# A third PSUM bank for a broadcast and its scan, logits in a shared bank, and a later place for the experts' output products

**Trace summary.** The page is one execution under the profiler, slowest core; times in us unless marked ns, Lnnn a source line. Parts: engine busy times, 40 slices in busy tenths (PEclk is TensorE's granted clock), DMA queues, the critical chain, the costliest instruction groups (busy, mean ns, idle before and its releaser), DMA issues.

```text
span 15161.3 us, 164660 instructions
## 1 busy us (share of the span) xinstructions
PE 8857.1 (58%) x29383; PEld 3439.3 (23%) x29383; DVE 12533.6 (83%) x19949; ACT 8160.1 (54%) x15252; POOL 6880.2 (45%) x5787
## 2 busy tenths in 40 slices
PE   4556555565555655556655556555565555655554
PEld 2222222222222222222222222222222222222221
DVE  4888888888888888888888888888888888888887
ACT  3555555555555555555555555555555555555554
POOL 2544445444444444444444444445444444444453
PEclk7666666666666666666666666666676666766666
DMA  2444444444334443344433444444444344443343
GB/s 69 104 115 104 101 100 102 119 105 103 100 98 117 107 106 100 92 115 114 103 99 96 112 114 104 101 100 102 117 106 102 98 102 115 105 106 99 96 118 89
DMA packets 993603, 1575.67 MB, mean 104 GB/s; under 512 B 320400, under 2 KB 723008, under 8 KB 992320
## 3 DMA queue, kind: packets, MB, share of 16 engines
q1 hardware_dynamic: 992320, 1562.62, 42.3%
HBM read 1498.01 MB, written 64.23 MB: 103 GB/s over the span
## 4 chain that ended last, share of the span: by engine, by line
DVE 45%; PE 26%; issue 16%; ACT 5%; DMA 3%; SPq 2%; DVEq 1%; POOL 1%; ACTq 0%; POOLq 0%
DVE pB L1147 14%; DVE pB L1144 9%; DVE state L1132 7%; PE pH L1284 6%; DVE hid L1084 5%; PE pY L1301 4%; PE pM L1336 3%; PE pY L1239 2%; PE pL L1260 2%; ACT hid L808 2%; PE pB L1346 2%; DMA xin<-in_x_dram 2%; PE pM L1214 2%; DVE ysum L1157 1%; PE pM L1364 1%
## 5 line engine op out<-in xcount | busy, mean ns | idle before, releaser
L689 POOL TENSOR_TENSOR ysum<-ysum,state 128x448 f32<-128x448 f32 (+1 forms) x3584 | 3683.7, 1028 | 5781.3 <-DVE state L1132 5762.8
L1147 DVE TENSOR_TENSOR_SCAN pB<-dA,pB 128x448 f32<-128x448 f32 (+1 forms) x4096 | 4010.0, 979 | 423.3 <-DVE pB L1144 0.9
L1144 DVE TENSOR_TENSOR pB<-dtx,pB 128x448 f32<-128x448 f32 (+1 forms) x4096 | 2302.0, 562 | 1334.9 <-PE pB L1346 1196.0
L1346 PE MATMUL pB<-bc,pickm 128*128 128x448 bf16 (+1 forms) x4096 | 1743.0, 431 | 2490.0 <-DVE state L1132 2459.9
L882 ACT ACTIVATE dA<-dt,A 128x440 f32<-128x440 f32 (+1 forms) x4096 | 2152.0, 604 | 847.5 <-POOL dt L670 834.5
L1132 DVE TENSOR_TENSOR state<-pB,rows_b 128x448 f32<-128x448 f32 (+1 forms) x4096 | 2289.1, 559 | 163.5 <-DMA rows_b<-rows_d 77.4
L1084 DVE TENSOR_TENSOR hid<-hid,mask 128x448 f32<-128x448 f32 (+1 forms) x3072 | 1978.8, 657 | 106.7 <-DMA mask<-weights_f_d 58.1
L1301 PE MATMUL pY<-hid,wout_f 128*64 128x448 f32 (+1 forms) x4096 | 1273.4, 713 | 779.3 <-DVE hid L1084 779.3
L808 ACT ACTIVATE hid<-pH,hbias_f 128x336 f32<-128x336 f32 (+1 forms) x2048 | 1088.4, 582 | 1132.3 <-PE pH L1284 1126.1
L1346 PEld LDWEIGHTS pB<-bc,pickm 128*128 128x128 bf16 x4096 | 429.9, 106 | 4834.0 <-DVE state L1132 3558.9
L1284 PE MATMUL pH<-dual_f,win_f 64*128 64x448 f32 (+1 forms) x4096 | 1185.9, 663 | 391.1 <-ACT hid L808 387.0
(11 more groups left out here) (177 smaller groups left out, 14013.0 us busy)
## 6 DMA issues: line engine op xcount, KB each, us to landing
rows_b<-rows_d SPq DMA_DIRECT2D x1024, 448.0 KB, 4.9
rows_b<-rows_d SPq DMA_DIRECT2D x1024, 336.0 KB, 4.7
mask<-weights_f_d SPq DMA_DIRECT2D x1024, 224.0 KB, 4.6
mask<-weights_f_d SPq DMA_DIRECT2D x1024, 168.0 KB, 4.3
mask<-weights_b_d SPq DMA_DIRECT2D x512, 224.0 KB, 4.3
mask<-weights_b_d SPq DMA_DIRECT2D x512, 168.0 KB, 3.5
xin<-in_x_dram SPq DMA_DIRECT2D x128, 196.0 KB
residual_d<-x SPq DMA_DIRECT2D x32, 784.0 KB, 4.9
```

The costliest lines, as they stand in the source:

```text
L689: TT(ysum[:, k % 2, :n], before, state[:, t % NST, :n], ALU.add).then_inc(sems["acc_done"], 1)
L1144: dve.tensor_tensor(h, dtx[:, k % 2, :n], h, ALU.mult).then_inc(sems["dBu_done"], 1)
L1147: dve.tensor_tensor_scan(out=h, data0=dA[:, s, :n], data1=h, initial=0.0, op0=ALU.mult, op1=ALU.add).then_inc(sems["scan_done"], 1)
L1346: mm(bank[:, :m], pickm[:, s:s + 1].broadcast_to([128, 128]), bc[:, k % 2, :m], start=True, stop=True).then_inc(sems["B_ready"], 1)
```

**Old kernel.**

- median of 3 runs: 15186.16 us (15158.33 to 15198.77)
- profiled execution: 15163.1 us, span 15161.3 us
- busy, VectorE: 12533.6 us (83%), 19949 instructions
- busy, TensorE: 8857.1 us (58%), 29383 matmuls
- busy, ScalarE: 8160.1 us (54%)
- busy, GpSimd: 6880.2 us (45%)
- mean granted TensorE clock: 0.675 of full speed

**Task.**

```python
x = x + conv3x3(ln(x))
t = t + moe(ln(t))            # gate, softmax, top 2, h = gelu(t @ W1 + b1), y = h @ W2 + b2
# Mamba: 128 inner channels, 16 states, a scan over 56 positions of each column
dA  = exp(einsum('btd,ds->btds', dt, A))
dBu = einsum('btd,bts->btds', dt * xc, Bm)
def step(h, inp):
    dA_t, dBu_t, C_t = inp
    h = dA_t * h + dBu_t
    return (h, einsum('bds,bs->bd', h, C_t))
x = x + out_of_mamba
t = t + moe(ln(t))
```

**Patch.** The banks for B and state become three, taken in turn, and the broadcast of a tick is issued two ticks ahead. The bank comes from the logits, which now take a shared bank: the 14 products of a routing run in one job, after all four pieces of the transposed tokens are there. The experts' output products and the copies of y stand half a tick later in the lists; the transposes of y keep their tick. Set-up uses the third bank for B where it used the one for logits.

```diff
-HBANKS, HSLOTS, NST = 2, 12, 4
+HBANKS, HSLOTS, NST, BBANKS = 2, 12, 4, 3
...
         put(tick, "B", "dual", "b", j)
-        put(tick + j % 2, "B", "logits", "b", j)
+    put(26, "B", "logits", "b")
...
         put(tick, "F", "dual", "f", j)
-        put(tick + j % 2, "F", "logits", "f", j)
+    put(34, "F", "logits", "f")
...
             free.append(half + 2)
+            half += 1
             put_half(half + 2, st, "expert_out", *pair)
             if pair[-1] == last[tag]:
                 put_half(half + 3, st, "y_copy", *pair[:2])
-                tick_ = half // 2 + 2
+                tick_ = (half - 1) // 2 + 2
                 put(S * (tick_ // S) + 9 if 3 <= tick_ % S <= 8 else tick_, st, "y_t", *pair[:2])
...
-          "conv_t": ("",), "y_t": ("",), "dual": ("",), "weights_t": ("",), "mstack": ("",)}
+          "conv_t": ("",), "y_t": ("",), "dual": ("",), "logits": ("",), "weights_t": ("",), "mstack": ("",)}
...
-        pB = [pb(f"pB{n}") for n in range(2)]
+        pB = [pb(f"pB{n}") for n in range(BBANKS)]
         pH = [pb(f"pH{n}") for n in range(HBANKS)]
-        pL, pY = pb("pL"), pb("pY")
+        pY = pb("pY")
...
                 def logits():
-                    dve.wait_ge(*upto("logits_ready", body.nth("logits", t) + 1))
-                    src = pL[0:TILE, 0:G * E].rearrange("p (g e) -> p g e", e=E)
+                    bank = shared(body, "logits", t)
+                    src = bank[0:TILE, 0:G * E].rearrange("p (g e) -> p g e", e=E)
...
-                dve.tensor_tensor(state[:, t % NST, :n], pB[t % 2][:, :n], rows_b[:, t // GS % CSLOTS, r:r + n],
+                dve.tensor_tensor(state[:, t % NST, :n], pB[t % BBANKS][:, :n], rows_b[:, t // GS % CSLOTS, r:r + n],
...
-                h = pB[t % 2][:, :n]
+                h = pB[t % BBANKS][:, :n]
...
-            def logits(body, a, t, j):
-                j0, n = GROUPS[j]
-                pe.wait_ge(*nth(f"dual_done_{t}", a, j + 1))
-                if j == 0:
-                    free(body, "logits", t)
-                for q in range(j0, j0 + n):
-                    i = mm(pL[0:TILE, q * WH * E:(q + 1) * WH * E], dual[t][:, q * TILE:(q + 1) * TILE],
+            def logits(body, a, t):
+                pe.wait_ge(*nth(f"dual_done_{t}", a, NG))
+                bank, ready = shared(body, "logits", t)
+                for q in range(JJ):
+                    i = mm(bank[0:TILE, q * WH * E:(q + 1) * WH * E], dual[t][:, q * TILE:(q + 1) * TILE],
                            gates[t][:, :], start=(q == 0), stop=(q == JJ - 1), skip_group_check=True)
-                if j == NG - 1:
-                    i.then_inc(sems["logits_ready"], 1)
+                i.then_inc(sems[ready], 1)
...
-                bank = pB[t % 2]
+                bank = pB[t % BBANKS]
                 m = cols(k)[-1]
                 if s == 0:
                     pe.wait_ge(*nth("bc_done", a, k + 1))
-                pe.wait_ge(*nth("g_done", a, t - 1))
+                user = t - BBANKS if t >= BBANKS else (TICKS_N - 1) // BBANKS * BBANKS + t - TICKS_N
+                user -= BBANKS if user >= 0 and t < BBANKS else 0
+                pe.wait_ge(*nth("g_done", a, user + 1))
                 mm(bank[:, :m], pickm[:, s:s + 1].broadcast_to([128, 128]), bc[:, k % 2, :m], start=True,
                    stop=True).then_inc(sems["B_ready"], 1)
 
             def core(body, a, k, s):
                 if S * k + s == 0:
-                    broadcast(a, 0)
+                    for t in range(BBANKS - 1):
+                        broadcast(a, t)
 
             def spread(body, a, k, s):
 
                 t = S * k + s
-                if t + 1 < TICKS_N:
-                    broadcast(a, t + 1)
+                if t + BBANKS - 1 < TICKS_N:
+                    broadcast(a, t + BBANKS - 1)
```

More of the change, by code:

```diff
@@ L217, in __init__ @@
                     seen += 1
-                if name == "logits" and args[1] == 0:
-                    take("logit", ("logits", args[0]), stage)
                 if name == "bias_in":
@@ L242, in bank @@
         return int(self.use[key][0][-1])
-BUFFERS = ("misc0", "misc1", "unit", "y", "ychan", "square", "logit", "bias0", "bias1",
+BUFFERS = ("misc0", "misc1", "unit", "y", "ychan", "square", "bias0", "bias1",
            *(f"mask{n}" for n in range(MSLOTS)))
@@ L257, in plan @@
         if stop - start > 1:
-            assert body.odd == odd and all(body.last[b] == last[b] for b in ("misc0", "misc1", "y", "ychan", "logit"))
+            assert body.odd == odd and all(body.last[b] == last[b] for b in ("misc0", "misc1", "y", "ychan"))
         base = {r: base[r] + (stop - start) * body.count[r] for r in BUFFERS}
@@ L402, in build @@
         sem("acc_done", NCH * (S - 1))
-        for n in ("misc_ready0", "misc_ready1", "h_ready", "gelu_done", "logits_ready", "weighed", *(f"bias_loaded{n}" for n in range(2)),
+        for n in ("misc_ready0", "misc_ready1", "h_ready", "gelu_done", "weighed", *(f"bias_loaded{n}" for n in range(2)),
                   *(f"mask_loaded{n}" for n in range(MSLOTS)), "expert_done", "sq_read",
@@ L932, in _ @@
                 set_up(dve.tensor_copy(dst[:, :], bank[:, 0:n]))
-            set_up(dve.tensor_copy(woutm[:, 0, :], pL[:, 0:C]))
-            set_up(dve.tensor_tensor(woutm[:, 1, :], pL[:, 0:C], lnw[:, :], ALU.mult))
+            set_up(dve.tensor_copy(woutm[:, 0, :], pB[2][:, 0:C]))
+            set_up(dve.tensor_tensor(woutm[:, 1, :], pB[2][:, 0:C], lnw[:, :], ALU.mult))
             assert count[0] == SETUP_DVE, count
@@ L1178, in _ @@
                                    (pH[0], state[:, 1, 0:128], 128), (pH[1], state[:, 2, 0:128], 128),
-                                   (pL, ysum[0:C, 0, 0:D], C)):
+                                   (pB[2], ysum[0:C, 0, 0:D], C)):
                 pe.transpose(bank[:, 0:m], rows_, ident[0:m, 0:m]).then_inc(sems["set_pe"], 1)
```

**After the run.** Faster: a run takes 3.7% less time than it did.

The changed kernel took 14606.65 us (median of 4 runs, 14599.58 to 14618.17) against 15175.83 us before (4 runs, 15158.33 to 15198.77): a ratio of 0.9625, 95% interval 0.9608 to 0.9641, or 569 us less. The profiled execution has a span of 14602.6 us.

A forecast was written before the change was run, and what follows sets the result against it. The prediction took VectorE to bound the kernel, busy 12533.6 us of a 15161.3 us span. Its terms summed as 15186 - 860 + 190 = about 14520 us, with a range of 14200 to 14880 us.

The forecast's parts named there:

- The wait for B: VectorE's product dt·x·B waiting for the broadcast B: about 65% of 1321 us, some 860 us, expected to go.
- The output products: Experts' output products half a step later on TensorE: part of the 1441.7 us its queue stands was to go.
- The copies of y: Copies half a step later, transposes unmoved: VectorE's 59.5 us wait for y may grow by 60 us.
- The logits: One piece in a shared bank, after all four token pieces: 2 us more for each of 64 routings, 130 us.
- 190 us of new waits: The added costs in the sum: 130 us for the logits and 60 us for the wait for y.
- VectorE's busy time: VectorE's own instructions were to change neither in number nor size; busy 12533.6 us before.
- The rival in which TensorE's work itself holds the steps back: Extra lead is used up once, waits for B remain: about 15600 us; slower by over 0.3% had chance 0.06.
- that rival's price for the transposes of y: In the case ending at about 15600 us, 256 transposes of y each wait 1 us more.

**Why the prediction was right, and where its terms were not.**

**The main cause.** The broadcast of B, the row for which VectorE's product dt·x·B waits in every step of the scan, is issued one step further ahead, which the third bank allows; this makes the kernel faster. With that alone changed (logits in the shared bank and output products at their early place on both sides) the time fell from 15108.4 to 14553.8 us, by 554.6 us where the whole change brought 569, and VectorE's wait for B from 1183.7 to 55.4 us. Around it the other two parts nearly cancel: logits in one piece in a shared bank bring 64.6 us by themselves (15173.0 to 15108.4), output products half a step later cost 52.8 us once the third bank is there (14553.8 to 14606.7). The shares depend on the order, since lead and place take away the same waits: with two banks the later place brings 162 us, and the third bank, added last, 303.4 us (14910.1 to 14606.7), still the largest part. TensorE's matmuls also ran faster with the third bank alone: the same 29383 took 8446.8 us in place of 8749.8, at a mean granted clock of 0.703 against 0.678. No run parts this from the lead; but where the third bank is added beside late output products, the wait for B falls from 752.0 to 10.3 us and the matmuls' time by 2% only (8850.3 to 8679.9 us).

**The wait for B: the right mechanism, a size too small.** The forecast let 65% of the named waits for B go, 860 us of 1321, and kept the rest for long bursts of TensorE work. In the changed kernel the wait that TensorE ended went from 1196.0 to 10.3 us, and the 125.4 us under issue stayed (127.6). A step is 3.7 us long and the mean wait was 1.8 us; of the longest wait for B, 7.7 us, 1.1 us is left. The long bursts do still reach VectorE, but at other reads than that of B, as shown below. TensorE's wait for a bank, 3132.3 us against 2459.9, is no sign of the lead: with the output products' later place alone it was 3201.3 us, with the third bank and their early place 2348.4. Three banks with only one step of lead, which would part the bank from the lead, were not tried.

**The output products: off the path.** The forecast had their later place relieve TensorE's queue, and it did: 1441.7 us of standing became 167.8. But with the third bank and the products at their old place the queue stood before them for 1315.8 us, and VectorE waited only 55.4 us for B. With two banks, where a standing queue still delays B, the later place was worth 162 us (15173.2 to 15011.2); beside the third bank it lost 52.8.

**The copies of y: the term that was mis-sized.** The forecast added 60 us of wait for the transposes of y; it grew by 343.6 us, from 59.5 to 403.1. One such place in the changed kernel, as a timeline (start us, length us, engine, line, operation, tiles; in brackets the idle time before it and what ended it):

```profile
7105.60 1.37 PE L1297 MATMUL pY<-hid,wout_b 128*64 128x448 f32 x4
...
7107.09 0.50 DVE L1117 TENSOR_TENSOR bc<-rest,bc 32x336 bf16<-32x336 f32 x1 [1.32 <-ACT bc L873]
...
7108.08 1.14 ACT L807 ACTIVATE hid<-pH,hbias_f 128x448 f32<-128x448 f32 x2
...
7109.64 0.59 ACT L864 ACTIVATE fac<-ex,fbias 128x336 f32<-128x336 f32 x1
7110.26 0.48 ACT L866 ACTIVATE fac<-fac 128x336 f32<-128x336 f32 x1
7110.65 0.53 ACT L818 ACTIVATE ychan<-pY 128x448 f32<-128x448 f32 x1
7111.23 0.40 PEld L1307 LDWEIGHTS pM<-ident,ychan 128*112 128x112 f32 x4 [2.46 <-ACT ychan L818]
7111.23 0.65 PE L1307 MATMUL pM<-ident,ychan 128*112 128x128 f32 x4 [2.25 <-ACT ychan L818]
...
7111.92 0.69 DVE L1092 TENSOR_TENSOR x<-pM,x 112x512 f32<-112x512 f32 x1 [4.32 <-PE pM L1307]
```

The last output product ends near 7107 us, but ScalarE's copy (L818) stands behind its gelus and exponentials and starts at 7110.65; the transposes and VectorE's addition follow at once, after 4.32 us of idle time. Product, copy, transpose and addition had fallen into one step. With only the later place in the kernel before this wait was 369.8 us; with products and copies at their old place it was 44.8 us with two banks and 218.6 with three. With three of the second mixture's four transposes a step later it fell by 182.6 us and the time by 89.6, so it does cost, though the wait for the next image's input grew by 95.5 us at the same time.

**The logits: the wrong sign by themselves.** The forecast charged 130 us for one piece in a shared bank. With that alone the kernel was 64.6 us faster and the wait for the logits fell from 131.7 to 26.4 us: the last of the four pieces had stood in the same step as the routing that reads it, and one piece ends a step earlier. The step is not all of it: four pieces with the last a step earlier took the wait away as well (30.8 us), but the kernel took 15279.0 us. In the changed kernel the wait is 189.1 us, 57.4 more than before; the third bank alone raised it from 26.4 to 188.9.

**What was missing: waits that the wait for B had covered.** When the third bank alone took 1128.3 us of it away, 555.4 us came back, at the places where VectorE reads what TensorE or ScalarE has only just made: y (+173.8), logits (+162.5), the convolution's input (+160.9), the exponentials (+58.2). VectorE arrives there sooner and the producer no sooner. One such place, first with two banks, then with three (logits in one piece and early output products both times):

```profile
7227.00 1.00 PE L1212 MATMUL pM<-ident,xh_f 112*128 112x112 f32 x4 [11.15 <-POOL xh_f L631]
...
7228.41 0.63 DVE L1142 TENSOR_TENSOR pB<-dtx,pB 128x448 f32<-128x448 f32 x1 [7.68 <-PE pB L1343]
```

```profile
6947.90 1.01 PE L1212 MATMUL pM<-ident,xh_f 112*128 112x112 f32 x4 [11.54 <-POOL xh_f L631]
...
6950.16 2.53 DVE L991 COPY cst<-pM 64x448 f32<-64x448 f32 x4 [5.36 <-PE pM L1212]
```

Both times TensorE's queue stands for over 11 us before the transposes of the convolution's input, until GpSimd has finished the normed tokens (`xh_f`). With two banks VectorE waits 7.68 us of that for B, whose broadcast stands behind those transposes. With three it has its B, runs one more step of the scan, and then waits 5.36 us for the transposes themselves. The two-bank run has 30 waits for B of over 7 us, the three-bank run none. At this place the wait has moved, and about a third of it is gained.

The forecast counted 190 us of new waits, all as costs of the moved jobs, and none of this kind. Too little taken off (860 us where 1185.7 went) and too little put back (190 us where the fall in idle time, 633.6 us, leaves some 550) set each other off. VectorE's busy time, which the forecast left as it was, rose by 74.9 us. So it is in part luck that the sum of 14520 us lay 87 us from the measured 14607, inside its range. The rival in which TensorE's work itself holds the steps back, at 15600 us, did not occur: with two steps of lead TensorE, 59% busy, leaves VectorE 10.3 us of waiting for B. But that rival's price for the transposes of y, 1 us for each of 256, was nearer to the measured 343.6 us (1.3 us each) than the forecast's 60.

**What to carry to other kernels.**

Where a bottleneck engine waits for a small producer step in another engine's in-order queue, look first at one more buffer and one more step of lead: here that brought 554.6 us, clearing the queue without it 162, and clearing it on top lost 52.8. Here about half of the wait came back elsewhere: before counting such a wait as gain, list the other reads of just-made results in the same queue, as they are hidden behind it. And move a job only together with the whole chain behind it: product, copy, transpose and addition need a step between them, not one for all.

**What the runs showed of the hardware that was not expected.**

VectorE's busy time rose by 74.9 us with the same instructions, 69.9 us of it in the experts' weighting, a product of two SBUF operands (1978.8 to 2048.7 us for 3072). The product of the state with C, which reads PSUM and SBUF, kept its time (2289.1 and 2289.2 us). A timeline of the kernel before shows a weighting alone and one beside GpSimd:

```profile
7018.27 0.49 DVE L1084 TENSOR_TENSOR hid<-hid,mask 128x336 f32<-128x336 f32 x1
...
7021.28 1.40 POOL L657 TENSOR_TENSOR lo<-lo,fac 128x448 f32<-128x448 f32 x1 [0.32 <-ACT fac L867]
...
7021.72 1.32 DVE L1084 TENSOR_TENSOR hid<-hid,mask 128x336 f32<-128x336 f32 x1
```

In this pair the same 336 columns take 0.49 us alone and 1.32 us when they begin 0.44 us into a GpSimd product of two SBUF tensors; they end 0.36 us after it. The Trainium skill, on the page "SBUF — State Buffer", section "SBUF: two separate sides", says that VectorE and GpSimd share a port pair as an exclusive lock, and that a VectorE instruction with two SBUF inputs competes for it with GpSimd's reads. This pair of rows agrees with that. Over the whole trace, weightings that begin outside any GpSimd operation on two tensors keep their means, 0.50 us (336 columns) and 0.61 us (448), before and after. Those that begin within one number 692 before, with means of 0.87 and 1.17 us, and 734 after, with 1.01 and 1.15 us: the 69.9 us lie in these meetings. What makes them more or longer stays open; it is not simply the shorter time, as the weightings take 2041.8 us with the output products' later place alone, at 15011 us, and 2036.5 us with the third bank and the early place, at 14554 us.
